# A four-layer graph network: order of the first loads, of the first norm and of two small steps on GpSimd

## Chip, cores and metric

The kernel runs on all 8 cores of one Trainium2 chip. Each core works on its own 4 of the 32 graphs; no data passes between cores. The metric is the device time of the slowest core, in microseconds (us), as the median of several runs.

## What is computed

Input are x, 32 graphs of 256 nodes with 128 features each, and one 256x256 adjacency per graph. Four residual layers follow one another, and each begins with `h = max(layernorm(x), 0)`:

```
x = x + L0(h, adj)   # agg = eps*h + adj@h; silu(rmsnorm(agg@W1 + b1)) @ W2 + b2, hidden width 512
x = x + L1(h, adj)   # convolution of 17 taps over the nodes, distance-weighted messages, gated update (GRU)
x = x + L2(h, adj)   # graph convolutions over five groups of 25 joints, fused
x = x + L3(h, adj)   # attention with exp logits, masked by adj, over all nodes
```

All of it is in float32; many matrix products are made of three products of a rounded high part and a low part. The change touches the start, up to the first matrix product with W1, and the order of a small step on GpSimd.

## The kernel before, in words

A core's 4 graphs are two pairs, p = 0 and 1; a pair has graphs g = 0 and 1, and each graph is two tiles of 128 nodes, so a pair has four tiles q = 0 to 3. Features or nodes lie on the 128 partitions. The kernel is written by hand: five engine programs, each a fixed list of steps, joined by named semaphores (`done[...]`). An engine takes its steps strictly in that order. The list of each engine stands at the end of its block.

Loads. SyncE issues (lines 316 to 327), without any wait: x of pair 0 (256 KB), its two adjacencies (256 KB each, one per graph), then x and the two adjacencies of pair 1, the layer 0 block `in2_s` (W2, b2, rms weight, 576 KB), `raw_c1` (64 KB), `dist_s`, `raw_c2` (1088 KB), `gate_s` and `tail_s`. ScalarE issues (lines 1677 to 1681) `epsI` (64 KB), `w1_raw` (256 KB), `b1_raw` (66 KB), `vec` (10 KB) and `kst` (130.5 KB), in that order. The issues of each engine go to a queue of its own.

The first norm, for each graph: VectorE takes bn_stats of two tiles (`norm_stats`, line 980), aggregates to mean and variance (`norm_mean`, line 985), which counts up `mean1`; GpSimd adds epsilon and raises to -1/2 (`rstd1`, line 1835); VectorE subtracts the mean and clips at 0 (`norm1_center`, line 1005) and then the scale is applied, to one tile by ScalarE (`norm1_apply`, 1471) and to the other by VectorE (`norm1_scale`, 1011). For pair 0 the order of VectorE is: stats of graph 0, stats of graph 1, centre 0, scale 0, centre 1, scale 1 (lines 1319 to 1324).

TensorE (lines 743 to 756) runs 15 warm-up products of a tile of ones (30 matmul instructions), `aggregate(0, 0)` and `aggregate(0, 1)` (line 366: wait for the graph's adjacency and for both parts of h), 3 more warm-up products, the four tiles of `hidden0` of pair 0, `aggregate(1, 0)` and `(1, 1)`, and then the transposes of the scaled hidden tiles. `hidden0` (line 379) opens with the product of ones and b1, waits for `w1_ready` at 2 and for `ag_lo`, and adds three products with W1. Its operands come from these steps: ScalarE `agg_high(0, 0)`, `w1_high`, `agg_high(0, 1)` (lines 1685 to 1687) round to the high parts, VectorE `agg_low(0, 0)`, `split_w1`, `agg_low(0, 1)` (lines 1325 to 1327) give the low parts.

Behind them VectorE makes the first norm of pair 1 (1328 to 1333), then `split_conv1` (line 920, waits for `raw_c1`), then `hidden0_scale(0, 0)` (line 1035), which needs the row scale `srs`. That comes from GpSimd: `rms` (line 1876) waits for ScalarE's sums of squares of two tiles, adds epsilon and takes the power. GpSimd's list (lines 1896 to 1909) is: memsets, `rstd1` of pair 0, `hidden_bias`, `clear_rows`, `rstd1` of pair 1, `batch_norm_roots` (line 1823, three instructions on `vec`), `rms(0, 0)`, `rms(0, 1)`, `rstd2(0, 0)`. The roots are read by VectorE in `batch_norms` (line 912, called at 1354, behind both halves of the second norm of pair 0). `split_dist` (line 924, called at 1342) scales a column of `vec`.

## Time and profile before

| what | value |
|---|---|
| median of 3 runs | 118.96 us (118.8 to 119.06) |
| profiled execution, its own time | 118.38 us |
| its span on core 0, the slowest of 8 (114.6 to 116.6) | 116.6 us |
| TensorE busy, matmul / weight load | 103.6 us (89%) / 89.5 us (77%) |
| VectorE / ScalarE / GpSimd busy | 77.6 (67%) / 53.0 (45%) / 35.6 (31%) us |
| chain that ended last, by engine | PE 65%, DVE 11%, DMA 6%, ACT 5%, issue 5%, POOL 4% |

The profile is of one execution, with times from the start of the span of a core. PE is TensorE's matmul, PEld its weight load, DVE VectorE, ACT ScalarE, POOL GpSimd, SP SyncE; a q behind a name is the engine's issuing side. The arrow `<-` in brackets at the end of a row gives the idle time ahead of it and what ended it. PEclk is the granted clock of TensorE as a share of full speed. The chain of waits follows the work that ended last back to the start. `us to landing` runs from a transfer's issue to its semaphore.

### The profile page before, as it was taken

The page shows a single profiled execution, that of the slowest core. Times are in us where ns is not written, and L with a number is a line of the kernel's source. Part 1 is how long each engine was busy: PE and PEld are TensorE (multiplying, and loading weights), DVE is VectorE, ACT ScalarE, POOL GpSimd, SP SyncE. Part 2 cuts the span into 40 slices and gives each one's busy share as a digit, 9 for nine tenths or more (in the row PEclk, how much of TensorE's full clock was granted, in tenths as well). Part 3 has the DMA queues.
Part 4 walks back from the last instruction along what each step waited for, and adds up shares of the span by engine and source line. Part 5 has one row for each costly group of instructions (what it writes and reads, how often), then busy time and mean ns, then how long its engine had stood idle before and what let it go on. Part 6 is the DMA issues. An engine that isn't in the chain of part 4 may idle for free.

```text
span 116.6 us, 2026 instructions; the slowest of 8 cores (114.6 to 116.6 us)
## 1 busy us (share of the span) xinstructions
PE 103.6 (89%) x706; PEld 89.5 (77%) x706; DVE 77.6 (67%) x236; ACT 53.0 (45%) x116; POOL 35.6 (31%) x79
## 2 busy tenths in 40 slices
PE   6979999998799998969998799999999989994960
PEld 6968888995579996958787589797998766882950
DVE  0545749789997888999579555461687385774332
ACT  0552747667659980716931306431236362424600
POOL 7795780087400077012000026061020020144120
PEclk9999999999999999999999999999999999999596
DMA  2989999950000000000000000000000000000022
GB/s 73 242 189 320 309 301 354 330 182 14 3 3 6 0 0 0 0 0 0 0 6 0 0 0 0 3 6 0 0 0 0 0 6 0 0 0 0 0 90 90
DMA packets 3023, 7.36 MB, mean 63 GB/s; under 512 B 480, under 2 KB 1504, under 8 KB 2758
## 3 DMA queue, kind: packets, MB, share of 16 engines
q1 hardware_dynamic: 2394, 6.70, 18.3%
q10 hardware_dynamic: 620, 0.54, 2.2%
q8 instruction: 5, 0.08, 0.3%
q14 instruction: 4, 0.03, 0.1%
HBM read 6.72 MB, written 0.52 MB: 62 GB/s over the span
## 4 chain that ended last, share of the span: by engine, by line
PE 65%; DVE 11%; DMA 6%; ACT 5%; issue 5%; POOL 4%; SPq 1%; DVEq 0%; ACTq 0%; POOLq 0%
DMA adjT_all<-in_dram 6%; PE pB L343 4%; PE pB L345 3%; PE pB L344 3%; PE pD L733 3%; PE pD L343 3%; PE pD L345 2%; PE pD L344 2%; PE pB L407 2%; PE pA L343 2%; PE pA L345 2%; PE pA L344 2%; PE pA L519 2%; PE pA L407 2%; POOL rs L1848 2%
## 5 line engine op out<-in xcount | busy, mean ns | idle before, releaser
L1859 POOL TENSOR_TENSOR ve<-mv,epsln 128x1 f32<-128x1 f32 x4 | 0.8, 192 | 32.1 <-DVE mv L1169 24.9
L1847 POOL TENSOR_TENSOR ve<-mv,epsln 128x2 f32<-128x2 f32 x4 | 2.6, 641 | 17.4 <-DVE mv L987 17.4
L982 DVE BATCH_NORM_STATS2 st<-x_all 128x6 f32<-128x128 f32 x24 | 5.5, 281 | 3.1 <-DMA x_all<-in_dram 3.0
L364 PE MATMUL pB<-ones 128*128 128x128 f32 x36 | 6.4, 356 | 1.0 <-DVE ones L910 1.0
L364 PEld LDWEIGHTS pB<-ones 128*128 128x128 f32 x36 | 6.2, 268 | 1.0 <-DVE ones L910 1.0
L1086 DVE TENSOR_TENSOR ex<-ex,adjT_all 128x512 f32<-128x512 f32 x4 | 2.9, 729 | 3.3 <-ACT ex L1545 3.3
L733 PE MATMUL pD<-hx,adjT_all 128*128 128x129 f32 x16 | 3.5, 407 | 1.5 <-DVE hx L1287 1.5
L733 PEld LDWEIGHTS pD<-hx,adjT_all 128*128 128x128 f32 x16 | 3.3, 317 | 1.7 <-DVE hx L1287 1.7
L993 DVE TENSOR_SCALAR xn<-x_all,mv,rs 128x128 f32<-128x128 f32 x8 | 3.2, 442 | 0.6 <-POOL rs L1848 0.6
L375 PE MATMUL pA<-adjT_all,h 128*128 128x256 f32 x8 | 2.6, 402 | 0.8 <-DMA adjT_all<-in_dram 0.8
L1125 DVE SCALAR_TENSOR_TENSOR gm<-tr,gh 128x512 f32<-128x512 f32 (+2 forms) x3 | 1.5, 513 | 2.6 <-ACT tr L1597 2.6
L1602 ACT ACTIVATE gn<-gm,vec 128x512 f32<-128x512 f32 (+2 forms) x3 | 1.7, 580 | 3.3 <-DVE gm L1131 3.3
L1848 POOL TENSOR_TENSOR rs<-ve,mhalf 128x2 f32<-128x2 f32 x4 | 3.1, 785 | 0.3
L1852 POOL TENSOR_TENSOR ve<-mv,epsln 128x4 f32<-128x4 f32 x2 | 0.4, 203 | 9.3 <-DVE mv L1252 9.3
L343 PE MATMUL pD<-y_hi,c_hi 128*128 128x256 f32 x9 | 3.2, 354 | 0.0
L407 PE MATMUL pB<-in_s,hb 128*128 128x128 f32 x24 | 3.2, 275 | 0.0
L407 PEld LDWEIGHTS pB<-in_s,hb 128*128 128x128 f32 x24 | 3.0, 192 | 0.0
L1535 ACT ACTIVATE ds_x<-pA,vec 6x512 f32<-6x512 f32 x2 | 1.4, 682 | 3.6 <-DVE ds_x L1072 3.6
L1880 POOL TENSOR_TENSOR srs<-sve,mhalf 128x2 f32<-128x2 f32 x4 | 2.9, 720 | 0.3
L1842 POOL TENSOR_TENSOR rs<-ve,mhalf 128x2 f32<-128x2 f32 x4 | 2.8, 706 | 0.3
L1894 POOL TENSOR_TENSOR dpow<-dsafe,mhalf 128x4 f32<-128x4 f32 x1 | 1.0, 1007 | 6.1 <-DVE dsafe L1190 6.1
L1308 DVE TENSOR_TENSOR den<-pD,ee 128x2 f32<-128x2 f32 x2 | 0.2, 154 | 3.9 <-PE pD L739 3.9
(500 smaller groups left out, 374.3 us busy)
## 6 DMA issues: line engine op xcount, KB each, us to landing
tail_s<-in_dram SPq DMA_DIRECT2D x1, 1729.5 KB, 19.2
raw_c<-in_dram SPq DMA_DIRECT2D x1, 1088.0 KB, 13.7
adjT_all<-in_dram SPq DMA_DIRECT2D x4, 256.0 KB, 8.0
in_s<-in_dram SPq DMA_DIRECT2D x1, 576.0 KB, 11.5
gate_s<-in_dram SPq DMA_DIRECT2D x1, 576.0 KB, 14.6
x_all<-in_dram SPq DMA_DIRECT2D x2, 256.0 KB, 5.7
out_dram<-x_all SPq DMA_DIRECT2D x4, 128.0 KB, 1.8
w_raw<-in_dram ACTq DMA_DIRECT2D x1, 256.0 KB, 5.4
```

Source lines behind the costliest of these rows:

```text
L343: mm(o, w_hi, m_hi, start=start, stop=False)
L344: mm(o, w_hi, m_lo, start=False, stop=False)
L345: return mm(o, w_lo, m_hi, start=False, stop=stop)
L364: mm(o[:, 0:P], ones[:], ones[:], start=True, stop=True)
L407: i = mm(bank0(p, q)[:, 0:D], hb[p][:, q, c * P:c * P + P], w2_s[:, c, :], start=(c == 0), stop=(c == C0 - 1))
L733: mm(bankD(p)[g][:, nt * (D + 1):(nt + 1) * (D + 1)], adjT(p, g, mt * NODES + nt * P, P), hx[:, g * TILES + mt, :], start=(nt == 0 and mt ...
L982: i = v.bn_stats(ln_st[k][0:n, q, :], tile)
L993: i = v.tensor_scalar(dst, tile, ln_mv[k][0:n, q, 0:1], ln_rs[k][0:n, q:q + 1], ALU.subtract, ALU.mult)
L1086: v.tensor_tensor(ex1[:, g, :], ex1[:, g, :], adjT(p, g), ALU.mult).then_inc(done["amask1"], 1)
L1842: g_.tensor_tensor(ln_rs["1"][:, qs], ln_ve["1"][:, qs], mhalf[:, qs], ALU.pow).then_inc(done["rstd1"], 1)
L1848: g_.tensor_tensor(ln_rs["2"][:, qs], ln_ve["2"][:, qs], mhalf[:, qs], ALU.pow).then_inc(done["rstd2"], 1)
L1880: g_.tensor_tensor(srs[p][:, qs], sve[p][:, qs], mhalf[:, qs], ALU.pow).then_inc(done["srs"], 1)
```

## The change

x of pair 0 comes in two loads, one per graph, each with a semaphore (`x_loaded0`, `x_late0`), both ahead of the adjacency. The load of W1 leaves ScalarE's list and is issued by SyncE behind the two adjacencies of pair 0 and ahead of x of pair 1. VectorE centres graph 0 right behind that graph's statistics, ahead of the statistics of graph 1, which wait for `x_late0`. GpSimd makes the first two row scales ahead of the batch norm roots. `split_dist` gets an additional wait for `vec`. To make room for the new semaphore, `mean3` and `mean5`, and `rstd3` and `rstd5`, become one semaphore each (`meanj`, `rstdj`), counted up twice for each pair.

```diff
--- before.py
+++ after.py
@@ -192,13 +192,13 @@
         pC = ctx.enter_context(nc.psum_tensor("pC", [P, W], F32))
         pD = [ctx.enter_context(nc.psum_tensor(f"pD{k}", [P, W], F32)) for k in range(2)]
 
-        names = """adj_loaded00 adj_loaded01 adj_loaded10 adj_loaded11 x_loaded0 x_loaded1 stored mean1 rstd1 xc1 h1_act h1_dve agg_mm ag_hi ag_lo
+        names = """adj_loaded00 adj_loaded01 adj_loaded10 adj_loaded11 x_loaded0 x_loaded1 x_late0 stored mean1 rstd1 xc1 h1_act h1_dve agg_mm ag_hi ag_lo
             bmsg w1_mm hsq srs u0 u_tr sT w2_mm  x1 mean2 rstd2 xn2
             h2_tr h2_hi h2_lo h2_full conv1_mm y1_hi y1_full y1_lo xs_full xs_hi xs_lo se_mm ds_cross ds_sq ds_hi
             dr dist_mm ex1 amask1 msg_mm  msg nmp_mm nm_hi nm_lo odd_mm odd_s xc_base conv2_mm xc_sum xc_hi
             xc_lo r_mm tr ghn_mm gh gm1 gin_mm gm gn z_mm tz ga gc go_tr x2
-            dgv dgm dpw xj_mm mean3 rstd3 xj t1_mm t1 hids_mm hidz_mm hs hz
-            us_mm uz_mm us0 us1 uz zs_mm zz_mm zrs zrz fus_mm x3s mean5 rstd5 xc5 j_tr jT jp_mm jf jhx mean4
+            dgv dgm dpw xj_mm meanj rstdj xj t1_mm t1 hids_mm hidz_mm hs hz
+            us_mm uz_mm us0 us1 uz zs_mm zz_mm zrs zrz fus_mm x3s   xc5 j_tr jT jp_mm jf jhx mean4
             rstd4 xn4 h4_tr h4T pr_mm efs exf eo ee hx u3_mm x4 x40 xb3 hxr hxa cf0 sc0""".split()
         done = {n: sem(n) for n in names}
 
@@ -305,6 +305,10 @@
             def load_x(p):
                 sp.dma_start(x_pair(p), x[p]).then_inc(done[f"x_loaded{p}"], 16)
 
+            def load_x_graph(g):
+                c = slice(g * TILES * D, (g + 1) * TILES * D)
+                sp.dma_start(x_pair(0)[:, c], x[0, :, c]).then_inc(done["x_late0" if g else "x_loaded0"], 16)
+
             def store(p, g):
                 half = slice(g * TILES * D, (g + 1) * TILES * D)
                 if p:
@@ -313,9 +317,11 @@
                     sp.wait_ge(done["x40"], 1)
                 sp.dma_start(out[p, :, half], x_pair(p)[:, half]).then_inc(done["stored"], 16)
 
-            load_x(0)
+            load_x_graph(0)
+            load_x_graph(1)
             load_adj(0, 0)
             load_adj(0, 1)
+            sp.dma_start(w1_raw[:], w1_dram).then_inc(w1_in, 16)
             load_x(1)
             load_adj(1, 0)
             load_adj(1, 1)
@@ -923,6 +929,7 @@
 
             def split_dist():
                 dve.wait_ge(dist_loaded, 16)
+                dve.wait_ge(first_loaded, 16)
                 ROOT2 = 2.0 ** 0.5
                 v.tensor_scalar(bse_c[:], bse_c[:], ROOT2, None, ALU.mult)
                 link(v.tensor_scalar(wse_raw, wse_raw, ROOT2, None, ALU.mult))
@@ -998,6 +1005,8 @@
             def norm1(p, g):
                 if g == 0:
                     dve.wait_ge(done[f"x_loaded{p}"], 16)
+                elif p == 0:
+                    dve.wait_ge(done["x_late0"], 16)
                 tiles = range(g * TILES, (g + 1) * TILES)
                 norm_stats("1", [(q, x_tile(p, q)) for q in tiles])
                 norm_mean("1", p, tiles)
@@ -1166,15 +1175,15 @@
             def norm3(p):
                 dve.wait_ge(done["xj_mm"], p + 1)
                 link(v.bn_stats(ln_st["3"][0:JR, 0, :], xjs))
-                v.bn_aggr(ln_mv["3"][0:JR, 0, :], ln_st["3"][0:JR, 0, :]).then_inc(done["mean3"], 1)
+                v.bn_aggr(ln_mv["3"][0:JR, 0, :], ln_st["3"][0:JR, 0, :]).then_inc(done["meanj"], 1)
 
             def norm3_center(p):
-                dve.wait_ge(done["mean3"], p + 1)
+                dve.wait_ge(done["meanj"], 2 * p + 1)
                 link(v.tensor_scalar(xc3[:], xjs, ln_mv["3"][0:JR, 0, 0:1], 0.0, ALU.subtract, ALU.max))
 
             def norm3_apply(p):
                 before(dve, "t1_mm", p)
-                dve.wait_ge(done["rstd3"], p + 1)
+                dve.wait_ge(done["rstdj"], 2 * p + 1)
                 v.tensor_scalar(xj[0:JR, :], xc3[:], ln_rs["3"][0:JR, 0:1], None, ALU.mult).then_inc(done["xj"], 1)
 
             def by_stack(t):
@@ -1226,10 +1235,10 @@
             def norm5(p):
                 dve.wait_ge(done["x3s"], p + 1)
                 link(v.bn_stats(ln_st["5"][0:JR, 0, :], x3s[:]))
-                v.bn_aggr(ln_mv["5"][0:JR, 0, :], ln_st["5"][0:JR, 0, :]).then_inc(done["mean5"], 1)
+                v.bn_aggr(ln_mv["5"][0:JR, 0, :], ln_st["5"][0:JR, 0, :]).then_inc(done["meanj"], 1)
 
             def norm5_center(p):
-                dve.wait_ge(done["mean5"], p + 1)
+                dve.wait_ge(done["meanj"], 2 * p + 2)
                 before(dve, "j_tr", p)
                 v.tensor_scalar(xc5[0:JR, :], x3s[:], ln_mv["5"][0:JR, 0, 0:1], 0.0, ALU.subtract, ALU.max).then_inc(done["xc5"], 1)
 
@@ -1317,8 +1326,8 @@
 
             fill_ones()
             norm1(0, 0)
+            norm1_center(0, 0)
             norm1(0, 1)
-            norm1_center(0, 0)
             norm1_scale(0, 0)
             norm1_center(0, 1)
             norm1_scale(0, 1)
@@ -1655,7 +1664,7 @@
 
             def joint_exp(p):
                 act.wait_ge(done["jp_mm"], p + 1)
-                act.wait_ge(done["rstd5"], p + 1)
+                act.wait_ge(done["rstdj"], 2 * p + 2)
                 before(act, "u3_mm", p, 2)
                 s(hxj[0:JR, D:D + 1], pC[0:JR, D + 1:D + 2], ACT.Exp, scale=ln_rs["5"][0:JR, 0:1]).then_inc(done["jf"], 1)
 
@@ -1675,7 +1684,6 @@
                 s(ee[p][:], ef_s[:, :, 0], ACT.Exp, bias=fconst[:, 0:1]).then_inc(done["eo"], 1)
 
             act.dma_start(epsI[:], eps_in).then_inc(eps_ident, 16)
-            act.dma_start(w1_raw[:], w1_dram).then_inc(w1_in, 16)
             act.dma_start(b1_raw[:], b1_in).then_inc(b1_loaded, 16)
             act.dma_start(vec[:], vectors).then_inc(first_loaded, 16)
             act.dma_start(kst[:], consts).then_inc(consts_loaded, 16)
@@ -1855,13 +1863,13 @@
                 g_.tensor_tensor(ln_rs["4"][:], ln_ve["4"][:], mhalf[:], ALU.pow).then_inc(done["rstd4"], 1)
 
             def rstd_joints(p, k):
-                pool.wait_ge(done["mean" + k], p + 1)
+                pool.wait_ge(done["meanj"], 2 * p + (2 if k == "5" else 1))
                 link(g_.tensor_tensor(ln_ve[k][:, 0:1], ln_mv[k][:, 0, 1:2], epsln[:, 0:1], ALU.add))
                 if k == "5":
                     before(pool, "ee", p)
                 else:
                     before(pool, "xj", p)
-                g_.tensor_tensor(ln_rs[k][:, 0:1], ln_ve[k][:, 0:1], mhalf[:, 0:1], ALU.pow).then_inc(done["rstd" + k], 1)
+                g_.tensor_tensor(ln_rs[k][:, 0:1], ln_ve[k][:, 0:1], mhalf[:, 0:1], ALU.pow).then_inc(done["rstdj"], 1)
 
             def attend_bias(p):
                 pool.wait_ge(done["xn4"], p + 1)
@@ -1901,9 +1909,9 @@
             clear_rows()
             rstd1(1, 0)
             rstd1(1, 1)
-            batch_norm_roots()
             rms(0, 0)
             rms(0, 1)
+            batch_norm_roots()
             rstd2(0, 0)
             rms(1, 0)
             rstd2(0, 1)
```

## Rows read from the trace of the kernel before

**Rows 1.** spans of the cores and mean granted TensorE clock

```profile
core 0: 116.6 us, clock 0.976
core 1: 115.5 us, clock 0.991
```

**Rows 2.** chain of waits, core 0: start us, us, what

```profile
1.63 7.20 DMA adjT_all<-in_dram
...
10.46 0.67 PE pB L364 x6
11.12 0.23 PE pB L386
...
17.54 1.22 PE pB L398 x8
```

**Rows 3.** chain of waits, core 1, the same columns

```profile
11.93 0.23 PE pB L386
...
18.27 0.89 PE pB L398 x8
```

**Rows 4.** windows: PE, PEld, DVE, ACT, POOL, PEclk, DMA, GB/s; then TensorE, cores 0, 1

```profile
105.00:108.00 3.00, 1.22 (x9) 0.79 (x7) 1.51 (x9) 1.39 (x6) 1.31 (x2) 0.94 0.00 0
108.00:111.00 3.00, 2.99 (x14) 2.99 (x15) 0.74 (x3) 1.83 (x6) 0.75 (x1) 0.50 0.00 0
...
108.01 3.51 PE L733 MATMUL pD<-hx,adjT_all 128*128 128x129 f32 x16 [1.48 <-DVE hx L1287]
...
108.35 2.05 PE L733 MATMUL pD<-hx,adjT_all 128*128 128x129 f32 x16 [1.48 <-DVE hx L1287]
```

**Rows 5.** timeline of VectorE, core 0: start us, us, engine, line, operation, tiles

```profile
9.03 0.69 DVE L1020 TENSOR_TENSOR w_lo<-w_raw,w_hi 128x512 fp32r<-128x512 f32 x1
...
16.17 0.23 DVE L906 CAST c_hi<-raw_c 128x128 fp32r<-128x128 f32 x1 [1.84 <-DMA raw_c<-in_dram]
...
16.65 1.40 DVE L1040 SCALAR_TENSOR_TENSOR hb<-pB,srs,in_s 128x512 f32<-128x512 f32 x2
```

**Rows 6.** timeline of GpSimd, core 0

```profile
13.99 0.23 POOL L1825 TENSOR_SCALAR bnw<-vec 128x1 f32<-128x1 f32 x1
...
15.45 0.69 POOL L1880 TENSOR_TENSOR srs<-sve,mhalf 128x2 f32<-128x2 f32 x1
...
23.57 1.08 POOL L1847 TENSOR_TENSOR ve<-mv,epsln 128x2 f32<-128x2 f32 x1 [6.48 <-DVE mv L987]
```

**Rows 7.** timeline of SyncE's queue, core 0

```profile
0.73 0.38 SPq L306 DMA_DIRECT2D x_all<-in_dram  x1
...
2.10 0.43 SPq L306 DMA_DIRECT2D x_all<-in_dram  x1
```

**Rows 8.** issue to landing on core 0 of x_all, adjT_all, w_raw; then x_all of core 1

```profile
DMA to landing us min/median/max: 3.2/5.7/8.1
...
DMA to landing us min/median/max: 5.2/8.0/9.3
...
DMA to landing us min/median/max: 5.4/5.4/5.4
...
DMA to landing us min/median/max: 3.1/5.6/8.1
```

**Rows 9.** windows of core 0, the same columns as rows 4

```profile
6.00:9.00 3.00, 2.17 (x15) 1.86 (x15) 1.26 (x5) 1.55 (x4) 2.82 (x5) 1.00 0.84 195
9.00:12.00 3.00, 3.00 (x19) 2.72 (x20) 1.75 (x7) 0.39 (x1) 1.35 (x7) 1.00 1.02 316
```

**Rows 10.** timeline of TensorE, core 0, the first aggregation

```profile
6.51 0.67 PE L375 MATMUL pA<-adjT_all,h 128*128 128x256 f32 x2
```

**Rows 11.** timeline of ScalarE, core 0

```profile
1.16 0.45 ACTq L1678 DMA_DIRECT2D w_raw<-in_dram  x1
...
8.37 0.62 ACT L1480 ACTIVATE w_hi<-w_raw 128x512 fp32r<-128x512 f32 x1
```

**Rows 12.** timeline of VectorE, core 1

```profile
17.04 1.41 DVE L1040 SCALAR_TENSOR_TENSOR hb<-pB,srs,in_s 128x512 f32<-128x512 f32 x2 [1.43 <-POOL srs L1880]
```

## Prediction

> **What bounds the kernel now.** Read first the spans of the cores [rows 1]: core 0 takes 116.6 us and ends last, core 1 takes 115.5. The profiled execution took 118.38 us, so 1.78 us lie around the span; the median of the runs shown is 118.96, 0.58 above that execution. Next the chain of waits of core 0 [rows 2]: from 1.63 to 8.84 us it is one DMA, the second adjacency load of pair 0. Then TensorE runs without a gap: the aggregation of graph 1, six warm-up matmuls, the bias matmul that opens the hidden layer at 11.12, four hidden tiles, two aggregations of pair 1, and the first transposes at 17.54. The whole change acts before that point; from there on 99.06 us remain to the end of core 0 (116.6 - 17.54). On core 1 [rows 3] the hidden layer opens at 11.93 and the transposes at 18.27. From the opening to the transposes it is 6.42 us on core 0 and 6.34 on core 1, so that stretch is rigid.
>
> Core 1 reaches the transposes 0.73 us later than core 0 and yet ends 1.1 us sooner. The reason is at the end [rows 4]: core 0 has a granted clock of 0.50 (the 1.2 GHz level) in 108 to 111 us, after TensorE had been busy 1.22 us of the 3 before it. The sixteen matmuls of the last attention take 3.51 us there and 2.05 on core 1. Spans say the same: core 0 needs 99.06 us from its transposes, core 1 needs 97.2 (115.5 - 18.27). So the slowest core is one with the slow tail, and what a run gains is what the start of such a core gains.
>
> Two other lines meet the transposes. VectorE stands 1.84 us idle until the 64 KB raw_c1 lands at 16.17, then splits it and scales the first two hidden tiles from 16.65 on, 1.40 us for both, so the first is there at 17.35 [rows 5]. And GpSimd computes the two batch norm roots before the first row scale [rows 6].
>
> **x in two loads.** It adds one issue of 0.38 us on SP's queue [rows 7], so the adjacency is issued at about 1.54 instead of 1.16. This is free if the transfers are backed up: x(0) is issued at 0.73 and lands 3.2 us later, at 3.93, and the first adjacency lands 5.2 us from its issue [rows 8], most of them behind x. The first half of x leaves 128 KB out, 0.4 us at 316 GB/s or 0.66 at 195 [rows 9], so it may land about half a microsecond before 3.93; VectorE's first statistics, its first centring (now ahead of the second statistics) and the row scale of graph 0 move up with it. But the warm-up matmuls run until the first aggregation starts at 6.51 [rows 10] with h ready, so what hides the gain is the warm-up, and I take 0. If that cover were gone, 0.4 us would be had. The centring of graph 0 is the same work in another place, and lies before the same wait. Against it: rows of 1 KB instead of 2 KB for 256 KB; at worst the stream slows by one issue, 0.4 us.
>
> The Trainium skill ("DMA: Bandwidth & Descriptors", section "Anatomy of one DMA") puts about 2 us of fixed cost on each DMA and adds the bytes over 436 GB/s. By that estimate half of x lands only 0.3 us sooner; the term of the sum stays 0 either way.
>
> **W1 behind the adjacency.** Now ScalarE issues W1 second, at 1.16 [rows 11], and it lands 5.4 us later, at 6.55, close to the first adjacency of the SP queue (6.4) [rows 8]. The two queues share the engines, and W1 holds 256 KB of them before the adjacency. Taking it out of the way: adj 1 now lands at 8.84 behind 768 KB of SP and some 386 KB of ACT (epsI, W1, b1). Afterwards it stands behind 768 KB and at most 270 (epsI, b1, vec, kst). That is 116 KB less at least and 256 at most; at 195 and 316 GB/s [rows 9] it comes 0.4 to 1.3 us sooner, 7.5 to 8.4. The aggregation of graph 1 (8.84 to 10.46, 1.6 us) and the warm-up (0.67) then end at 9.8 to 10.7, against 11.12.
>
> W1 itself moves up against that. It becomes the fourth 256 KB load of SP, where x(1) stands now, which lands at 10.2 (2.10 + 8.1) [rows 7, 8]. By then 1024 KB of SP and 396 of ACT (epsI, W1, b1, vec) are through; for W1 it will be 1024 and 270, 126 KB less: 0.40 to 0.65 us, so W1 lands at 9.55 to 9.8. Behind it come ScalarE's rounding and VectorE's subtraction, which run from 8.37 to 9.72 today: 1.35 us [rows 5, 11]. The hidden layer opens at 10.9 to 11.15. So the wait on W1, hidden until now, becomes the later one, and what is late next on core 0 is W1: a gain of 0 to 0.2. Queued behind the waits are ScalarE's rounding of the second aggregation and VectorE's agg_low of it, for which the third hidden tile waits; that tile comes 1.9 us after the opening, so they are covered. On core 1, x(1) lands after the same 8.1 us [rows 8], so the same working opens the hidden layer at about 11.0 against 11.93: 0.9 us. x(1) now has W1 ahead of it in its own queue and off the other: the bytes before it are the same apart from kst, and VectorE needs it only behind the low part of the second aggregation, which comes after the landing in both.
>
> **What the second gate leaves.** Bytes ahead of raw_c1 do not change: 256 KB leave ACT and enter SP. If it lands at 16.17 again, the first tile is scaled at 17.35 and the transposes of core 0 stay at 17.5, whatever TensorE has gained. On core 1 that split was not waited for (its VectorE waited for the row scale until 17.04 [rows 12]), so its 0.9 us are limited by little but TensorE.
>
> The Trainium skill ("DMA: Bandwidth & Descriptors", section "Issuing engines are not separate DMA queues") says that DMAs of all issuing engines run on the same 16 engines and interleave, and that issuing on several saves only sequencer time. By it the change is a pure reordering, and raw_c1 gains exactly nothing; that is the gate rival below.
>
> **Row scales ahead of the roots.** The three instructions of the roots are 13.99 to 15.18, about 1.2 us; srs of tiles 0 and 1 then comes at 14.9 rather than 16.14 [rows 6]. On core 0 VectorE is not ready before 16.65. On core 1 the row scale is what VectorE waited for, to 17.04 [rows 12], so its first tile is there at 17.75, but TensorE was at its aggregations until about 18.2: worth 0 at first, and it keeps the scale from becoming the gate once TensorE is earlier. The roots move behind the second pair, to some 17.7; the next norm on GpSimd starts at 23.57 after 6.48 us of idleness [rows 6], and VectorE reads the roots behind that norm. Cost 0, hidden by this idleness; without it, the 1.2 us would fall on the second norm. The renamed counters, and the added wait for vec in split_dist (issued in the first microseconds, used behind the first four scaled tiles), are waits already met: 0, and under 0.1 at worst.
>
> **The sum.** Core 0 of the profiled execution: x 0, hidden layer -0.1, roots 0: 118.3. A late core such as core 1: -0.9 at the opening, of which raw_c1 and the scale may take 0.3, so -0.6. The runs shown are 0.58 above the profiled one, as they are if the slowest core starts late and also has the slow tail: 18.27 + 99.06 + 1.78 = 119.1. So I take the middle of 0.1 and 0.6, -0.35: 118.6. Its own range is 118.3 to 118.9.
>
> **Rivals.** About 0.2%, 0.24 us, is what a measurement of this kernel can tell from no change.
> 1. *The gate holds (same).* raw_c1 lands at 16.17 or so on the core that ends last; VectorE's 1.84 us idle there [rows 5] speak for it, core 1 against it. Gain 0 to 0.1: 118.9.
> 2. *W1 decides (slower).* The split of x, kst and the turns of the two queues eat the 126 KB, and W1 lands where x(1) does now, 10.2. Opening at 10.2 + 1.35 + 0.05 = 11.6 against 11.12: +0.48, 119.4. It decides from W1 landing later than 9.72. For: the working above leaves only 0.1 us of room on core 0. Against: a late core still gains (11.6 against 11.93).
> 3. *The slow tail goes.* A shifted start may leave every core at the high clock in the last attention; a core at the low level pays 3.51 - 2.05, about 1.5 us [rows 4]; without it core 1 gives 115.5 + 1.78 + 0.58 = 117.9, less its 0.35: 117.5. Against: cores 0 and 1 differ by 0.73 us at the transposes, so no common shift clears them all. The Trainium skill ("TensorE: Matmul & The Clock Gate", section "Part 1: The HAM clock gate") says the activity window runs free of the kernel's start; by that rule a common shift leaves the chance per core as it is.
> 4. *The change does not do what it says*: the adjacency lands no sooner since x's second issue delays it by what W1 gives up. Then it is rival 1 or 2.
>
> **How the numbers follow.** Forecast 0.46, gate 0.27, W1 0.22, tail 0.05. Faster: most of the forecast (0.42), a little of the gate (0.02), the tail: 0.49. Same: 0.25 of the gate, 0.04 of the forecast: 0.29. Slower: 0.22. The range goes from 118.1, where a late core gives its whole 0.9, to 119.4; outside are the tail and the far part of rival 2.
>
> **What would show it.** Right: adj 1 landing at 7.5 to 8.4, no DMA wait ahead of the second aggregation, TensorE idle between the warm-up's end and the opening with w1_lo as the releaser, the opening at 10.8 to 11.2 on all cores (now 11.12 to 11.93), srs of tile 0 before 15.2, roots after 16.5. Wrong: W1 landing after 9.8; the adjacency no sooner; the transposes of the slowest core at 17.5 or later with VectorE waiting for raw_c1; a wait of VectorE for x(1).

## The result, and the profile after

The kernel after takes 119.8 us (median of 22 runs) against 118.75 us for the kernel before (22 runs, interleaved with them). The ratio is 1.0072, 95% interval 1.0041 to 1.0103: slower by 0.7%, where 118.6 us and a gain of 0.35 us had been forecast. The ratios, here and below, and the mean spans compare only executions in the faster of the program's two states; the landings of split_alone, small_late, fewer_warm, late_adj and x_four_loads were read in an execution of the slower one.

The spans of the cores of the profiled execution (119.56 us):

```profile
core 0: 116.0 us, clock 0.965
core 1: 115.9 us, clock 0.994
core 2: 117.7 us, clock 0.980
core 3: 116.0 us, clock 0.993
core 4: 114.4 us, clock 0.994
core 5: 117.1 us, clock 0.978
```

Core 0, the slowest of before [rows 1], has gained 0.6 us; core 2, with the slow tail (clock 0.98), now ends last. Its chain of waits (start us, us, what):

```profile
2.58 8.47 DMA w_raw<-in_dram
11.08 0.64 ACT w_hi L1489
11.74 0.70 DVE w_lo L1029
12.48 0.50 PE pB L349
...
18.86 0.87 PE pB L404 x8
```

In [rows 2] the long piece was the second adjacency, to 8.84. Here it is W1, to 11.05, then its rounding and subtraction, then the first product with W1. Core 5 shows the same chain. On cores 1 and 7 it is still the adjacency, on core 1:

```profile
2.10 7.79 DMA adjT_all<-in_dram
9.94 0.70 PE pA L381 x2
```

It lands at 9.89 there. What stood between the landing of W1 and the hidden layer is seen on core 2, first on VectorE, then on TensorE (timelines; start us, us, then the group, in brackets the idle time ahead):

```profile
11.74 0.69 DVE L1029 TENSOR_TENSOR w_lo<-w_raw,w_hi 128x512 fp32r<-128x512 f32 x1 [1.94 <-ACT w_hi L1489]
```

```profile
9.84 0.38 PE L382 MATMUL pA<-epsI,h 128*128 128x128 f32 x2
10.06 0.83 PE L370 MATMUL pB<-ones 128*128 128x128 f32 x6
10.65 0.47 PE L392 MATMUL pB<-b_hl,ones_r 128*128 128x512 f32 x1
12.48 0.50 PE L349 MATMUL pB<-w_hi,ag_hi 128*128 128x512 f32 x1 [1.36 <-DVE w_lo L1029]
```

The aggregations, the warm-up and the bias product were over; TensorE stood 1.36 us for the low part of W1. This is the wait that takes the place of the old one.

SyncE's queue on core 0, and behind it the medians from issue to landing on core 2 (DMA issues: KB each, us):

```profile
0.73 0.86 SPq L310 DMA_DIRECT2D x_all<-in_dram  x2
1.64 0.90 SPq L303 DMA_DIRECT2D adjT_all<-in_dram  x2
2.58 0.43 SPq L324 DMA_DIRECT2D w_raw<-in_dram  x1
3.05 0.43 SPq L306 DMA_DIRECT2D x_all<-in_dram  x1
```

```profile
x_all<-in_dram SPq DMA_DIRECT2D x2, 128.0 KB, 3.1
w_raw<-in_dram SPq DMA_DIRECT2D x1, 256.0 KB, 8.5
x_all<-in_dram SPq DMA_DIRECT2D x1, 256.0 KB, 8.8
```

The adjacency is issued 0.48 us later than before (1.64 against 1.16). What the engines do meanwhile is in the windows of core 3 (busy time and instructions of PE, PEld, DVE, ACT, POOL, then PEclk, DMA share, GB/s):

```profile
2.50:3.50 1.00, 1.00 (x6) 1.00 (x6) 0.34 (x2) 0.76 (x1) 1.00 (x3) 1.00 1.06 209
3.50:4.50 1.00, 1.00 (x7) 1.00 (x6) 0.88 (x5) 0.73 (x2) 0.88 (x4) 1.00 0.40 46
4.50:5.50 1.00, 1.00 (x8) 1.00 (x8) 0.84 (x6) 0.30 (x1) 0.69 (x2) 1.00 0.72 241
```

Right behind the two halves of x there is a trough of 46 GB/s. It is the lowest of the eight cores; the others moved 88 to 256 GB/s in that window. The same window of core 0:

```profile
3.50:4.50 1.00, 1.00 (x7) 1.00 (x6) 0.93 (x6) 0.69 (x2) 0.88 (x4) 1.00 0.48 90
```

Core 0 has a deep trough too, and yet its second adjacency landed at 8.16, sooner than the 8.84 of before. So a trough by itself does not say when a load lands.

The second gate of core 0, first on VectorE, then on GpSimd:

```profile
14.21 0.23 DVE L912 CAST c_hi<-raw_c 128x128 fp32r<-128x128 f32 x1 [0.42 <-DMA raw_c<-in_dram]
14.47 0.29 DVE L913 TENSOR_TENSOR c_lo<-raw_c,c_hi 128x128 fp32r<-128x128 f32 x1
14.68 1.40 DVE L1049 SCALAR_TENSOR_TENSOR hb<-pB,srs,in_s 128x512 f32<-128x512 f32 x2
```

```profile
13.71 0.76 POOL L1888 TENSOR_TENSOR srs<-sve,mhalf 128x2 f32<-128x2 f32 x1
...
16.09 0.23 POOL L1833 TENSOR_SCALAR bnw<-vec 128x1 f32<-128x1 f32 x1
...
22.61 1.08 POOL L1855 TENSOR_TENSOR ve<-mv,epsln 128x2 f32<-128x2 f32 x1 [5.31 <-DVE mv L994]
```

raw_c1 was split from 14.21 on (16.17 in [rows 5]), and the roots moved from 13.99 [rows 6] to 16.09 with 5.31 us of idleness behind them.

**The cores together.** Averages are used here, since single landings differ by a microsecond from core to core. The table has, for each kernel, means over the eight cores of its profiled execution, read from each core's timeline: the landing of the last piece of x of pair 0, of the adjacency of graph 1 and of W1, the start of the first product with W1 ("opens"), and the rate over the first 5 us (windows 0 to 5). The span column is the mean core span over the runs compared, less that of the kernel before in the same comparison; "ratio" is that of the times, with its interval. The groups of experiments ran on different chips, each with the kernel before beside it.

| kernel | x | adj 1 | W1 | opens | GB/s | span | ratio |
|---|---|---|---|---|---|---|---|
| before | 3.94 | 8.78 | 7.61 | 11.28 | 140 | 0 | 1 |
| after | 4.64 | 8.93 | 10.11 | 11.74 | 120 | see below | 1.0072 (1.0041-1.0103) |
| w1_alone | 4.49 | 7.63 | 9.73 | 11.35 | 143 | +0.13 | 1.0013 (0.998-1.0046) |
| split_alone | 5.16 | 9.44 | 5.70 | 12.44 | 119 | +0.51 | 1.0045 (1.0004-1.0086) |
| roots_alone | 4.26 | 9.09 | 7.56 | 11.53 | 136 | -0.13 | 0.9987 (0.9954-1.0019) |
| no_w1_wait | 4.66 | 9.44 | 10.66 | 12.00 | 119 | +0.05 | 1.0006 (0.9963-1.0049) |
| x_one_load | 4.02 | 7.48 | 9.67 | 11.22 | 145 | -0.09 | 0.9981 (0.9945-1.0017) |
| x_two_queues | 3.90 | 8.20 | 8.86 | 12.19 | 140 | +1.14 | 1.0148 (1.0102-1.0195) |
| x_by_rows | 6.94 | 9.85 | 5.98 | 14.49 | 97 | +3.26 | 1.026 (1.0221-1.0299) |
| small_late | 4.08 | 7.49 | 8.69 | 10.41 | 155 | -0.79 | 0.9924 (0.99-0.9949) |
| fewer_warm | 4.50 | 7.58 | 8.44 | 10.78 | 141 | -0.84 | 0.9924 (0.9884-0.9965) |
| late_adj | 4.57 | 9.07 | 5.64 | 11.48 | 141 | +0.34 | 1.0014 (0.9982-1.0045) |
| split_small_late | 4.71 | 8.34 | 9.51 | 11.27 | 115 | +0.04 | 0.9989 (0.997-1.0008) |
| small_late_w1_act | 4.15 | 9.04 | 7.68 | 11.50 | 135 | +0.07 | 1.0 (0.9974-1.0026) |
| x_around_adj | 6.52 | 7.73 | 8.67 | 11.26 | 125 | +0.04 | 0.999 (0.9959-1.002) |
| adj_one_load | 3.95 | 7.34 | 8.09 | 11.06 | 138 | -0.28 | 0.9943 (0.992-0.9965) |
| x_four_loads | 4.91 | 8.67 | 9.64 | 11.84 | 94 | +0.20 | 1.0004 (0.9958-1.005) |
| late_small | 4.08 | 7.66 | 8.57 | 10.69 | 147 | -0.28 | 0.9971 (0.9928-1.0013) |
| later_small | 3.98 | 8.16 | 9.04 | 10.99 | 110 | -0.21 | 0.9995 (0.9962-1.0028) |
| split_adj_act | 5.50 | 7.54 | 8.74 | 10.68 | 151 | -0.41 | 0.9952 (0.9916-0.9988) |

How far two executions differ can be read from kernels with the same first loads. Between before and roots_alone the mean landing of adjacency 1 differs by 0.31 us (8.78 and 9.09) and the opening by 0.25; between after and no_w1_wait the landing differs by 0.51 (8.93 and 9.44) and the opening by 0.26. Between w1_alone and x_one_load the rate in 3.5 to 4.5 us is 268 against 216 GB/s. Smaller differences than these between two rows of the table show nothing by themselves.

Two relations hold in the profiled executions. The opening follows the later of two things: the start of the aggregation of graph 1 plus 2.3 us, or the end of W1's low part; the means keep to it within 0.2 us, save in x_two_queues and x_by_rows (later) and with a shorter warm-up (sooner). And from the first transposes to the end a core needs 97.4 to 97.7 us with the high clock in the last attention and 98.8 to 99.3 with the slow tail, in every kernel. So what an edit of the first loads does to the start of the transposes, it does to the end.

From before to after the mean opening moves by 0.46 us (11.28 to 11.74), the mean start of the transposes by 0.45 (17.44 to 17.89) and the mean span of the profiled executions by 0.42 (115.53 to 115.95). The latest core's transposes move by 0.58 (18.11 to 18.69).

### The profile page after: what moved, and what is told of

Same layout as the page of the kernel before. It is cut to its first block, busy times and chain, and to the rows that moved or that the text cites. A ratio compares the mean times of both kernels' runs of the same rounds, so it can differ in the third digit from the quotient of the medians.

```text
span 117.7 us, 2027 instructions; the slowest of 8 cores (114.4 to 117.7 us)
## 1 busy us (share of the span) xinstructions
PE 104.2 (88%) x706; PEld 90.3 (77%) x706; DVE 77.8 (66%) x236; ACT 52.8 (45%) x116; POOL 35.8 (30%) x79
## 4 chain that ended last, share of the span: by engine, by line
PE 63%; DVE 12%; DMA 7%; ACT 6%; issue 5%; POOL 4%; SPq 1%; DVEq 0%; ACTq 0%; POOLq 0%
DMA w_raw<-in_dram 7%; PE pB L349 4%; PE pB L351 3%; PE pB L350 3%; PE pD L739 3%; PE pD L349 3%; PE pD L350 2%; PE pD L351 2%; PE pB L413 2%; PE pA L350 2%; PE pA L349 2%; PE pA L351 2%; PE pA L525 2%; PE pA L413 2%; POOL rs L1856 1%
## 5 line engine op out<-in xcount | busy, mean ns | idle before, releaser
L370 PE MATMUL pB<-ones 128*128 128x128 f32 x36 | 7.4, 394 | 1.0 <-DVE ones L916 1.0
L370 PEld LDWEIGHTS pB<-ones 128*128 128x128 f32 x36 | 7.1, 305 | 1.0 <-DVE ones L916 1.0
L739 PEld LDWEIGHTS pD<-hx,adjT_all 128*128 128x128 f32 x16 | 2.8, 275 | 1.7 <-DVE hx L1296 1.7
L1500 ACT ACTIVATE hsq<-pB 128x512 bf16<-128x512 f32 x3 | 1.8, 597 | 2.0 <-PE pB L351 2.0
```

Source lines behind the costliest of these rows:

```text
L370: mm(o[:, 0:P], ones[:], ones[:], start=True, stop=True)
L739: mm(bankD(p)[g][:, nt * (D + 1):(nt + 1) * (D + 1)], adjT(p, g, mt * NODES + nt * P, P), hx[:, g * TILES + mt, :], start=(nt == 0 and mt ...
```

## The experiments

**First: the parts alone.** W1's load alone (the diff is against before):

```diff
             load_adj(0, 1)
+            sp.dma_start(w1_raw[:], w1_dram).then_inc(w1_in, 16)
             load_x(1)
...
-            act.dma_start(w1_raw[:], w1_dram).then_inc(w1_in, 16)
```

> The kernel before with one edit: the load of W1 is issued by SyncE behind the two adjacencies. Theory 1 (W1 decides): W1 lands at 10 to 11 us, w1_lo ends at about 11.5 in the mean of the cores (10.77 before, 11.52 after the whole change), the transposes start about 0.4 us later than the 17.44 of before, and the time is 0.3 to 0.8% longer. Theory 2 (the split of x delays what follows it): W1 by itself lands by 9.7, the transposes come at 17.4 or sooner, and the time is the same or shorter. Theory 3 (GpSimd's new order): nothing changes.

Measured: adjacency 1 at 7.63, W1 at 9.73, opening 11.35, ratio 1.0013. The landings are those of the prediction (7.5 to 8.4, 9.55 to 9.8). The gain is not: 11.35 against 11.28. The kernel before opened at 11.28 on the mean of its cores, so the 11.93 of core 1 was the latest of the eight.

The split of x alone, with the centring and the wait that belong to it (against before; the shared counters and the added wait for `vec` of the kernel after are in it too):

```diff
-            load_x(0)
+            load_x_graph(0)
+            load_x_graph(1)
...
+            norm1_center(0, 0)
             norm1(0, 1)
-            norm1_center(0, 0)
```

> The kernel before with x of pair 0 in two loads and graph 0 centred ahead of the statistics of graph 1; W1 stays on ScalarE and the roots stay ahead of the row scales. Theory 1: the adjacencies land where they do in the kernel before, transposes at 17.4 to 17.5 in the mean, time within 0.2%. Theory 2: the second half of x and the adjacency land 0.3 to 0.7 us later, the transposes at 17.8, time 0.3 to 0.6% longer. Theory 3: nothing changes.

Measured: adjacency 1 at 9.44 (8.78), opening 12.44 (11.28), ratio 1.0045 (1.0004 to 1.0086), the only part whose interval lies above 1.

The roots behind the row scales alone:

```diff
-            batch_norm_roots()
             rms(0, 0)
             rms(0, 1)
+            batch_norm_roots()
```

> The kernel before with the batch norm roots behind the first two row scales (and the wait for vec in split_dist). Theories 1 and 2: srs comes 1.2 us sooner on the cores whose VectorE waited for it, TensorE has no use for that, transposes at 17.4 to 17.5 in the mean, time within 0.2%. Theory 3 (the roots, later, hold up a norm or VectorE): 0.3% or more longer.

Measured: 0.9987 (0.9954 to 1.0019), mean span -0.13. Nothing that can be told from zero.

**Second: what after waits for.** The kernel after, with W1's parts made from x of pair 0, so that nothing waits for W1's load; this leaves W1 out of the products.

```diff
-                act.wait_ge(w1_in, 16)
-                s(w1_hi[:], w1_s, ACT.Copy).then_inc(w1_ready, 1)
+                act.wait_ge(done["x_loaded0"], 16)
+                act.wait_ge(done["x_late0"], 16)
+                s(w1_hi[:], x_pair(0), ACT.Copy).then_inc(w1_ready, 1)
```

> The changed kernel with all its loads, but the high and low parts of W1 are made from x of pair 0, which has long landed; SyncE waits for W1 only ahead of its last two loads. It leaves out the use of W1. Theory 1: the hidden layer opens when the aggregations and warm-up are done, about 11.0 in the mean (9.22 + 1.9, where the kernel before has 11.28 and the changed one 11.74), the transposes come at 17.3 to 17.5, and the time is that of the kernel before or up to 0.3% shorter. Theory 2: the adjacencies are what is late, the opening stays at 11.6 or later and the time stays 0.5 to 0.8% above the kernel before.

Measured: 1.0006 (0.9963 to 1.0049), opening 12.00. In the profiled execution the opening is no sooner without the wait, as the adjacency is just as late there (9.44): the lateness sits in the whole stream. The time, though, is that of the kernel before, as the first expectation had it, and its interval overlaps that of after (from 1.0041) only at the edge. So part of the loss may be the wait for W1; the two readings do not agree, and this run does not decide between them.

The kernel after with x in one load again, all else kept:

```diff
-            load_x_graph(0)
-            load_x_graph(1)
+            load_x(0)
```

> The changed kernel with x of pair 0 in one load again (W1 behind the adjacency, centring and roots as changed). Theory 2, that the whole loss is the split of x: mean span of all cores and runs 115.8 to 115.9 us (115.93 for the kernel before, 116.28 for the changed one), time within 0.2% of before or shorter. Theory 1, that W1's place costs the loss: span 116.2, time 0.5% longer or more.

Measured: adjacency 1 at 7.48 against 8.93, W1 at 9.67 against 10.11, ratio 0.9981 (0.9945 to 1.0017), which lies clear of the 1.0041 to 1.0103 of after. The split is what costs. The predicted landings were those of this kernel.

**Third: what about the split costs it.** Two loads of 64 rows of 2 KB instead of two with 128 rows of 1 KB (against before):

```diff
-            load_x(0)
+            for h in (slice(0, P // 2), slice(P // 2, P)):
+                sp.dma_start(x_pair(0)[h, :], x[0, h, :]).then_inc(done["x_loaded0"], 16)
```

> The kernel before with x of pair 0 in two loads of 64 partitions each, whose rows keep 2 KB; the first norm waits for both. Theory 2a, the additional load (its issue and the turn that it gives ScalarE's queue) costs: the adjacencies land some 0.5 us later than in the kernel before and the mean span is 116.2 to 116.4. Theory 2b, the short rows of 1 KB cost: landings and span as before, 115.9.

Measured: 2.6% slower; x lands at 6.94 and the opening is at 14.49, which neither expectation had. Here fewer partitions in a load were far worse than shorter rows; why x itself came 3 us later stays open.

The halves on two queues (against x_one_load; the second half is ScalarE's first load, W1 goes back to ScalarE, the roots stand ahead of the row scales):

```diff
-            load_x(0)
+            load_x_graph(0)
...
+            act.dma_start(x_pair(0)[:, TILES * D:W], x[0, :, TILES * D:W]).then_inc(done["x_late0"], 16)
             act.dma_start(epsI[:], eps_in).then_inc(eps_ident, 16)
+            act.dma_start(w1_raw[:], w1_dram).then_inc(w1_in, 16)
```

> x split by graph, but graph 1's half is issued by ScalarE ahead of epsI; SyncE has one load ahead of the adjacency, W1 follows epsI on ScalarE, roots as before. If the extra issue and turn on SyncE's queue ahead of the adjacency are the cost (2a): first adjacency lands with epsI at 5.5 to 6.5, second with W1 at 8 to 8.8, mean span 115.6 to 115.9, time the same or 0.3% shorter. If the short rows are (2b): span 116.2 or more.

Measured: x complete at 3.90, 140 GB/s over the first 5 us, as with one load. So rows of 1 KB by themselves do not lower the rate. By the letter of the expectation the longer span would speak for the short rows, but the 1.5% that it loses have another source: b1 lands at 9.37 on the mean, and the opening waits for the bias that GpSimd builds from it.

One x load, with the adjacency issued at 1.53 instead of 1.16 (against before):

```diff
             load_x(0)
+            sp.wait_ge(pool_link, 2)
             load_adj(0, 0)
```

> The kernel before with one load of x; SyncE waits ahead of the first adjacency for GpSimd's second linked memset, which ends at 1.51 us, so the adjacency is issued about 0.4 us later, as behind a second load of x. If the cost of the split is its issue on SyncE: the adjacencies land 0.5 us later or more than before and the mean span is 116.2 to 116.6 (before: 115.95). If it is something about two loads behind one another in one queue: span 115.9 to 116.1.

Measured: adjacency 1 at 9.07 (8.78), rate 141, ratio 1.0014 (0.9982 to 1.0045), mean span +0.34. There is no trough, and 0.3 us of landing is no more than two executions differ by. The ratio cannot tell the delay from nothing, but the mean span lies where the first expectation had it (+0.25 to +0.65), and split_alone had +0.51. The landing fits neither expectation well. So the later issue by itself can be a good part of what the split costs in time; this run does not clear it.

**Fourth: the stream without the small loads.** One x load, W1 behind the adjacencies, `kst` and `vec` on SyncE's queue behind x of pair 1, the roots behind the row scales:

```diff
             load_x(1)
+            sp.dma_start(kst[:], consts).then_inc(consts_loaded, 16)
+            sp.dma_start(vec[:], vectors).then_inc(first_loaded, 16)
...
-            act.dma_start(vec[:], vectors).then_inc(first_loaded, 16)
-            act.dma_start(kst[:], consts).then_inc(consts_loaded, 16)
```

> A version meant to be faster: x in one load, W1 on SyncE behind the two adjacencies, roots behind the row scales, and kst and vec issued by SyncE behind x of pair 1, so that ScalarE's queue holds only epsI and b1. If what passes in ScalarE's queue is what delays the adjacency and W1: second adjacency lands at 7 to 7.6, W1 at 8.3 to 9, the hidden layer opens at 10.5 to 10.9, transposes at about 17.0, mean span 115.3 to 115.6, time 0.3 to 0.6% shorter. If raw_c1 or the warm-up becomes the gate: 0 to 0.2% shorter.

Measured: 0.9924 (0.99 to 0.9949), mean span -0.79: ahead of both kernels, and with fewer_warm below the fastest version. W1 lands at 8.69 and the hidden layer opens at 10.41. On TensorE of core 0:

```profile
6.58 0.67 PE L378 MATMUL pA<-adjT_all,h 128*128 128x256 f32 x2 [0.27 <-ACT h L1479]
...
9.86 0.48 PE L389 MATMUL pB<-b_hl,ones_r 128*128 128x512 f32 x1
10.18 0.39 PE L346 MATMUL pB<-w_hi,ag_hi 128*128 128x512 f32 x1
...
16.33 0.90 PE L401 MATMUL pB<-kst,hb 128*128 128x128 f32 x5
```

On this core the transposes start at 16.33 against 17.54 [rows 2], and the first aggregation waits for h, not for a DMA. The same with two x halves in front:

> The changed kernel with kst and vec issued by SyncE behind x of pair 1, so it is small_late plus the split of x and the centring order. If the split costs only by letting kst and vec pass ahead of the adjacency (turns of the two queues): adjacencies as in small_late (5.7 and 7.5), mean span 115.0 to 115.2. If the split costs by itself: first adjacency at 6.3 to 6.8, second at 8.2 to 8.8, mean span 115.5 to 115.8.

Measured: adjacency 1 at 8.34, opening 11.27, ratio 0.9989. The split eats 0.86 us of opening and nearly all of the gain (0.997 to 1.0008 against 0.99 to 0.9949), without `vec` or `kst` in the way. And small_late with W1 back on ScalarE's queue:

> small_late with W1 left on ScalarE behind epsI: tells whether small_late gains by kst and vec alone or also by W1's place. If W1's place matters once the small loads are away: adjacency 2 at 8.3 to 8.8, mean span 115.5 to 115.8, against 115.06 of small_late. If only kst and vec matter: 115.0 to 115.2.

Measured: adjacency 1 at 9.04, ratio 1.0. W1's place is worth its 0.8% here, though it was worth nothing alone: with `kst` and `vec` out of the other queue, W1 lands a microsecond sooner (8.69 against 9.73 in w1_alone). Four warm-up products fewer on top of small_late (13 and 1 instead of 15 and 3):

> small_late with 13 warm-up products of ones ahead of the aggregations instead of 15 and 1 instead of 3 ahead of the hidden layer. If the warm-up is what is late in small_late now: first aggregation 0.2 to 0.5 us sooner, hidden layer opening at 10.15, where W1's low part ends, mean span 114.8 to 114.95, time 0.1 to 0.2% below small_late. If the granted clock of TensorE is lost or rises later for it: slower than small_late.

Measured: 0.9924 (0.9884 to 0.9965), the same as small_late. No gain from a shorter warm-up can be seen, though in this execution x itself landed at 4.50 (4.08 in small_late) and the first aggregation started at 7.29 (6.76), so the profile does not test it well.

**Fifth: dose and place of the short loads**, all against small_late. The adjacency of graph 0 between the halves:

```diff
-            load_x(0)
+            load_x_graph(0)
             load_adj(0, 0)
+            load_x_graph(1)
             load_adj(0, 1)
```

> The kernel with one x load, W1 behind the adjacencies and vec and kst at SP's end (adjacency of graph 1 landing at 7.5 on average, mean span 0.88 us below before) with its first x load split, but the adjacency of graph 0 put between the halves. If the cost comes from two half loads standing directly behind one another (8.34 against 7.49 when they did), the adjacency of graph 1 now lands by 7.8 and the mean span stays 0.6 us or more below before. If every additional small load at the head costs about 1 us of the stream wherever it stands, it lands at 8.3 or later and the mean span is at most 0.2 us below before. The adjacency of graph 0 then tells nothing by itself, since it has 128 KB less ahead of it; the second half of x lands near 5.7 to 6.5.

Measured: adjacency 1 at 7.73, as the first theory has it, but the span gains nothing (+0.04). The second half lands at 6.52, and here the scaling of graph 0 stands behind the statistics of graph 1 on VectorE, so the first aggregation starts at 7.63 on the mean (6.76 in small_late). The landing speaks against a fixed price for each short load; the span lies where the second expectation had it, but with the first aggregation late it tells nothing of the stream. And there is a trough here too, 130 GB/s in 3.5 to 4.5 us on the mean of the cores (148 in after), though the adjacency of graph 0 was issued at 1.16 and the one of graph 1 lands within 0.24 us of small_late.

Both adjacencies of pair 0 in one load of 512 KB:

```diff
-            load_adj(0, 0)
-            load_adj(0, 1)
+            sp.dma_start(adjT(0, 0, 0, 2 * W), adjT_in[0]).then_inc(done["adj_loaded00"], 16)
```

> The same fast kernel with both adjacencies of pair 0 in one load of 512 KB with rows of 4 KB: one boundary less. If each load's end or start costs the stream something, this load lands sooner than 7.49, near 7.0, and W1 behind it too (8.69 to about 8.2); the aggregation of graph 0 starts later (it must wait for both), but the opening of the hidden layer, at 10.41 on average, moves to 10.0 to 10.2. If only short rows cost (below 2 KB), nothing lands sooner: 7.5 and 8.7, and the aggregations, both now behind the landing, open the hidden layer at about 7.5 + 3.3 = 10.8 or later, 0.4 us worse.

Measured: 7.34 and W1 at 8.09 (7.49 and 8.69 in small_late), yet the opening is 11.06 and the mean span -0.28 against -0.79: less gained than in small_late, as the first aggregation now waits for both, though the intervals of the two ratios overlap. Neither expectation had both halves right.

x of pair 0 in four loads of 64 KB:

```diff
-            load_x(0)
+            for q in range(Q):
+                t = slice(q * P, q * P + P)
+                sp.dma_start(x_pair(0)[:, t], x[0, :, t]).then_inc(done["x_loaded0"], 16)
```

> The same fast kernel with x of pair 0 in four loads of 64 KB with rows of 512 bytes. If the cost is one of boundaries, two more than with the two halves add about 0.85 us each: the adjacency of graph 1 lands at 9.2 to 10.0 (7.49 with one load, 8.34 with two) and the mean span is 0.8 us or more above before. If the cost is paid once, for the first landing that finds the next load short, it lands at 8.3 to 8.6 as with two and the mean span stays about at before's. If it comes from SP's issuing alone, three issues more are 1.1 us: 8.6.

Measured: adjacency 1 at 8.67 (median of the cores 8.63), mean span +0.20. So a price of about 0.85 us for each further load falls: 9.2 was its least. The trace shows a trough here as well. On core 5, the issues, and behind them the packets in 3.4 to 4.5 us:

```profile
0.73 1.79 SPq L318 DMA_DIRECT2D x_all<-in_dram  x4
2.56 1.65 SPq L303 DMA_DIRECT2D adjT_all<-in_dram  x2
```

```profile
DMA packets 131, 0.06 MB, mean 55 GB/s; under 512 B 21, under 2 KB 128, under 8 KB 131
```

The adjacency has packets of 2 KB and was issued at 2.56; up to 4.5 only 3 of 131 packets are that large. In small_late the same stretch of core 5 ran at 160 GB/s. From this came a third theory: **a load's first packets come 1 to 2 us behind its issue, and a short head is through before then.** Its first half can be read from the size of the packets on SyncE's queue, since those of a split x have 1 KB (512 bytes with four loads) and those of the adjacency 2 KB. The first packet of the adjacency starts 1.5 us behind its issue on the mean in after (3.16), 1.45 in split_small_late and 1.9 with four loads. The second half does not hold for the changed kernel: on all eight cores of after, and on all eight of split_small_late, the adjacency's first packet starts before the last one of x. With four loads it starts behind it on two cores and with it on one.

**Sixth: the issue of the adjacency by itself.** small_late, one x load, the adjacency held back by the end of a GpSimd memset, to 1.53 and to 2.28:

```diff
             load_x(0)
+            sp.wait_ge(pool_link, 2)
             load_adj(0, 0)
```

> The fast kernel (one x load, W1 behind the adjacencies, vec and kst on SP's queue) with the adjacency of graph 0 issued at about 1.53 instead of 1.16, by a wait on a GpSimd memset; nothing else is changed. Theory A, SP's queue runs dry: the first packets of a load come 1 to 2 us after its issue, and x is through before the adjacency's packets are there. One x load of 256 KB lasts to about 3.5 to 4, so a start near 3.0 is still covered and little is lost: adjacency 1 by 7.5 to 7.9, mean span at least 0.6 us below before. Theory B, each further load costs the stream by itself: nothing is lost, 7.5, and 0.85 us below before. Theory C, every late issue is paid in full or more: 7.9 to 8.3.

```diff
             load_x(0)
+            sp.wait_ge(pool_link, 3)
             load_adj(0, 0)
...
-                g_.memset(y1_hi[:].bitcast(F32), 0.0)
+                link(g_.memset(y1_hi[:].bitcast(F32), 0.0))
```

> The same with the adjacency issued at about 2.25, between its issue in the kernel with two x halves (1.64) and in that with four x loads (2.57). Theory A: the first packets of the adjacency come at about 4.0 to 4.3, x is through at about 3.5, so for 0.5 to 1 us the engines have almost nothing: a rate under 100 GB/s in some half microsecond between 3 and 4.5 us as in the kernel with four loads, adjacency 1 at 8.2 to 8.8, W1 at 9.3 to 9.8 and the mean span within 0.3 us of before. Theory B (the count of loads, not the time of issue): adjacency 1 at 7.5 to 7.9 and no such trough.

Measured: at 1.53 adjacency 1 lands at 7.66 and the rate is 147; at 2.28 it lands at 8.16, W1 at 9.04, and the rate is 110. Core 4 in 3.5 to 4.5 us, small_late (adjacency issued at 1.16), then later_small (2.28):

```profile
3.50:4.50 1.00, 1.00 (x7) 1.00 (x6) 0.08 (x1) 0.00 (x0) 0.64 (x2) 1.00 1.25 235
```

```profile
3.50:4.50 1.00, 1.00 (x7) 1.00 (x6) 0.30 (x2) 0.00 (x0) 0.77 (x2) 1.00 0.61 19
```

No x was split in either, and the trough of the kernel after is there. The mean over the cores in that window is 292 GB/s in small_late and 85 in later_small (148 in after, 123 in split_small_late, 89 with four loads). W1 landed a little sooner than expected (9.04 against 9.3 to 9.8), since the rate recovers behind the trough. The span of late_small gained less than expected, 0.28 against 0.6. By mean span the issue at 1.53 costs about half a microsecond against small_late, hardly less than the one at 2.28 (-0.21), though only the second has the trough and a landing that is clearly later (8.16). The two were taken on another chip than small_late, and the intervals of the ratios of late_small and small_late overlap.

The converse: two halves directly behind one another, but the adjacency of graph 0 first on ScalarE's queue, at 0.72 (against split_small_late):

```diff
-            load_adj(0, 0)
             load_adj(0, 1)
...
+            act.dma_start(adjT(0, 0), adjT_in[0, :, 0:W]).then_inc(done["adj_loaded00"], 16)
             act.dma_start(epsI[:], eps_in).then_inc(eps_ident, 16)
```

> The kernel with two x halves directly behind one another on SP, vec and kst at SP's end, and the adjacency of graph 0 issued first on ScalarE's queue, at 0.73, ahead of the identity and b1. Theory A: the adjacency's packets are there from 2 us on and bridge what the halves leave open, so the rate stays up: adjacency 0 by 5.0 to 5.5, adjacency 1 at 7.0 to 7.6, although the halves stand behind one another. Theory B (two short loads in a queue cost about 1 us of the stream): adjacency 1 at 8.0 or later. b1 and the identity land later (about 7 and 5), so the opening of the hidden layer and the span tell nothing of the theories here; I expect a mean span between 0.5 below before and 0.3 above it.

Measured: adjacency 1 at 7.54, 151 GB/s over the first 5 us, ratio 0.9952. Core 4, the windows as above:

```profile
2.50:3.50 1.00, 1.00 (x6) 1.00 (x6) 0.00 (x0) 1.00 (x1) 1.00 (x3) 1.00 0.99 354
3.50:4.50 1.00, 1.00 (x7) 1.00 (x6) 0.55 (x3) 0.30 (x2) 0.65 (x2) 1.00 1.69 181
```

The split is still in place and its cost in landing is gone: 7.54 against 8.34, as good as without a split (7.49). The adjacency of graph 1 has one load fewer ahead of it in its own queue here, and in time the interval (0.9916 to 0.9988) overlaps that of split_small_late, so the run shows a way around the cost more than its cause.

## Why the prediction was wrong, by its own steps

**What bounds the kernel**: held. The opening sets the transposes, the transposes the end, and the slowest core of the profiled execution is one that is late and has the slow tail (core 2: 18.69 + 99.0).

**x in two loads**, taken as 0 and 0.4 us at worst: this step failed. It said that the later issue "is free if the transfers are backed up", and took them as backed up because x and the adjacency landed in turn. With the issue at 1.64 and two halves in front, that did not hold. The first half of x did land 0.6 us sooner (3.33 against 3.94), as the prediction had it, but the second half landed 0.7 us later (4.64). The cost is 1.45 us of the adjacency's landing (8.93 against 7.48) and 0.52 of the opening (11.74 against 11.22); in the second pair (split_small_late and small_late, which differ by the order of the centring too) 0.85 and 0.86. Taking the split out in these two pairs shows that the split costs, and the intervals of the ratios are apart in both. How much of that is the adjacency's issue, 0.4 us or so later, is open: late_adj (+0.34) and late_small (-0.28 against -0.79) leave room for half a microsecond of span, so it is not shown to be free.

The mean rate in 3.5 to 4.5 us is 123 to 156 GB/s in the four kernels with x halved by graph and both adjacencies behind the halves in the same queue, and 184 or more in every kernel with one load of x and the adjacency issued by 1.53. So a trough goes with the split, but it is not shown to be the way in which the split costs.

The Trainium skill ("DMA: Bandwidth & Descriptors", section "Anatomy of one DMA", on the path of GpSimd) puts most of a DMA's fixed time behind its last byte; the prediction applied its figure to loads of SyncE. The rows here show a share ahead of the first byte: no core moves a byte before 1.7 us, with x issued at 0.73, and the adjacency of after starts 1.5 us behind its issue.

**W1 behind the adjacency**: its landings held where x is one load (adjacency 7.5 to 7.6, W1 9.7), and so did the 1.35 us behind W1 (11.05 to 12.43 on core 2, 1.38). In the kernel after, both landings slipped: 8.93 and 10.11. "W1 landing after 9.8" and "the adjacency no sooner" had been named as the signs of a miss; they came together, rival 4 with rival 2 as its outcome. The adjacency landed at 8.93 against 8.78, so W1's 256 KB had left the way and the split had taken back what that gave (7.48 to 7.63 without the split). Rival 2 priced the opening at +0.48; the mean moved by 0.46. The median moved by 1.05 us, or 0.85 by the ratio (0.0072 x 118.75); the part beyond 0.46 may be that of the slowest core, whose landing is the latest of eight. Whether the spread itself grew is not shown.

**The sum's -0.35**: a second term that was mis-sized, apart from the split. It took core 1 (transposes at 18.27) as the slow core of most runs and gave it 0.9 at the opening, though core 1 was the latest of its execution. The mean of the cores was 17.44, and with W1 moved and x in one load the opening is at 11.22 to 11.35 against 11.28. So W1's move alone measured 1.0013, and with one x load the whole change 0.9981.

**The second gate** (raw_c1 at 16.17): did not hold core 0 or core 2. It was split from 14.21 on core 0 and from 15.66 on core 2, and the first tile was scaled ahead of TensorE's need. The landing of one small load in one execution was no bound for the others.

**Roots behind the row scales**: 0, as said; the 6.48 us that were to cover them are 5.31 now. **The slow tail** took three cores before (0, 4, 6) and three after (0, 2, 5): no change.

**What stays open.** Why two halves cost what they do. Four things in the traces speak against the simple account that the queue runs dry:

- The adjacency's packets had begun on every core of after before x was through. Some of these first packets are slow: the first eight of core 0 take 1.09 us each on the mean, where one takes 0.08 in an undisturbed stretch. In later_small ten packets of SyncE's queue took 60% of the engines' time on core 4 in the trough. So what was there was slow as well as scarce.
- Within one kernel the depth of the trough does not tell the landing. In after the cores with 88 and 90 GB/s (6 and 0) have adjacency 1 at 8.43 and 8.16, and the core with 130 (1) has it at 9.89.
- x_around_adj has a trough and an adjacency that is hardly later.
- Up to the landing of adjacency 1 the mean rate is higher in after than in x_one_load (177 against 160 GB/s). What differs is how much else is through by then: 1224 KB of SyncE's queue against 928, where 768 KB are enough for the adjacency, and 270 KB of ScalarE's against 191. So data of later loads had passed ahead of the adjacency's last part. In the second pair the rates are 162 and 168 and SyncE's queue has moved 1141 and 1047 KB.

Whether slow first packets of the adjacency are what let the others pass is not tested.

## What to carry to other kernels

Do not take a load at the head of a queue to be free to split because what follows seems backed up: here two halves of 128 KB instead of one load of 256 KB cost the load behind them 0.85 us of landing and the kernel some 0.7% (0.9989 against 0.9924). Nor is a later issue sure to be free: with one load in front, an issue at 2.28 instead of 1.16 cost 0.67 us of landing, and by the mean spans even the one at 1.53 may cost about half a microsecond. If the split is wanted, try the next large load on the other queue. A wait that several loads feed is read over all cores, and in more than one execution: one core's landing of one load was off by a microsecond in both directions, and the mean of eight cores by up to half of one.

## What was not expected of the hardware

Loads of two queues land roughly in turns, whatever their size. In before the first adjacency and W1 land at 7.19 and 7.61, x of pair 1 and `vec` at 10.02 and 10.20, the third adjacency and `kst` at 11.47 and 11.76 (means over the cores): the second, fourth and fifth loads of each side, though `vec` has 10 KB and x 256. So in this kernel a small load placed fourth on one queue waits as long as the large one placed fourth on the other. The pairing is rougher elsewhere: in w1_alone `vec` comes 0.8 us behind the second adjacency, both third, and in late_adj, where the adjacency is issued late, W1 comes 1.6 us ahead of the first adjacency, both second. The Trainium skill ("DMA: Bandwidth & Descriptors", section "Issuing engines are not separate DMA queues") has the queues interleave on the same engines; the landings agree. That the turn goes by load is a reading of these landings, not shown in the packets.
